# VectorE adds the directions' sum in its copy, ScalarE copies the turned input, softplus in two passes, and VectorE takes every 32nd product

**Profile.** One profiled execution on the slowest core, in us unless ns is written; L12 is line 12 of the kernel. 1 busy time (PEld: TensorE's weight loads), 2 busy tenths in 40 slices (PEclk: granted clock), 3 DMA queues, 4 the chain that ended last, 5 costly groups with the idle time before them and its releaser, 6 DMA issues. The chain is left out here.

```text
span 27346.1 us, 528123 instructions
## 1 busy us (share of the span) xinstructions
PE 24903.8 (91%) x194956; PEld 21071.1 (77%) x194956; DVE 25871.8 (95%) x25494; ACT 24532.0 (90%) x48383; POOL 22723.1 (83%) x17291
## 2 busy tenths in 40 slices
PE   3998789999999999999999999999999999999988
PEld 1776458888888888888888888888888888888877
DVE  7999989999999999999999999999999999999995
ACT  2776459999999999999999999999999999999986
POOL 0000029999999999999999999999999999999996
PEclk7999899999999999999999999999999999999999
DMA  4112223333333333333333333333333333333334
GB/s 163 49 54 77 93 97 119 119 119 119 119 118 118 119 130 134 133 134 133 135 133 133 132 133 134 134 134 134 133 133 133 132 134 134 132 135 132 134 143 164
DMA packets 1455694, 3409.69 MB, mean 125 GB/s; under 512 B 97716, under 2 KB 1148760, under 8 KB 1173464
## 3 DMA queue, kind: packets, MB, share of 16 engines
q1 hardware_dynamic: 1453144, 3375.95, 34.8%
HBM read 2921.54 MB, written 454.03 MB: 123 GB/s over the span
## 5 line engine op out<-in xcount | busy, mean ns | idle before, releaser
L1116 DVE TENSOR_TENSOR_SCAN s_h<-s_da,s_h,s_db 128x512 f32<-128x512 f32 x16256 | 19371.9, 1258 | 613.6 <-PE s_db L1019 609.1
L1151 POOL TENSOR_TENSOR s_prod<-s_h,s_cb 128x1024 f32<-128x1024 f32 x8192 | 19479.4, 2378 | 528.1 <-DVE s_h L1116 450.6
L1082 ACT ACTIVATE s_da<-s_delta,a_neg 128x512 f32<-128x512 f32 x16384 | 10855.8, 711 | 533.0 <-DVE s_h L1116 533.0
L1071 ACT ACTIVATE s_dxb<-s_dx,s_btok 128x256 f32<-128x256 f32 x24576 | 10619.2, 497 | 47.7 <-PEq L56 47.4
L1016 PE MATMUL s_db<-eye,s_dxb 128*128 128x128 f32 x49152 | 8248.0, 277 | 1472.0 <-issue 791.4
L1032 PE MATMUL s_py<-eye,s_prod 128*128 128x128 f32 x65536 | 8494.3, 273 | 10.3 <-POOL s_prod L1151 10.0
L1016 PEld LDWEIGHTS s_db<-eye,s_dxb 128*128 128x128 f32 x49152 | 5643.2, 141 | 3479.4 <-issue 2913.6
L1032 PEld LDWEIGHTS s_py<-eye,s_prod 128*128 128x128 f32 x65536 | 7432.4, 141 | 13.1 <-POOL s_prod L1151 13.1
L1019 PE MATMUL s_db<-s_bdiag,s_dx 128*128 128x128 f32 x32768 | 6338.7, 275 | 0.0
L1019 PEld LDWEIGHTS s_db<-s_bdiag,s_dx 128*128 128x128 f32 x32768 | 4951.6, 191 | 0.0
L1133 POOL TENSOR_SCALAR s_bdiag<-eye,s_btok 128x128 f32<-128x128 f32 x8192 | 3072.9, 375 | 225.9 <-POOLq L56 225.9
(11 more groups left out here) (135 smaller groups left out, 19261.2 us busy)
## 6 DMA issues: line engine op xcount, KB each, us to landing
s_cb<-c_rows SPq DMA_DIRECT2D x2048, 1024.0 KB, 4.7
s_xt<-xc_tok SPq DMA_DIRECT2D x1024, 256.0 KB, 5.3
y<-s_yt SPq DMA_DIRECT2D x1024, 256.0 KB
s_yb<-y SPq DMA_DIRECT2D x768, 256.0 KB, 5.3
xc_tok<-c_ot SPq DMA_DIRECT2D x32, 2048.0 KB, 7.5
o_y<-y SPq DMA_DIRECT2D x64, 1024.0 KB, 6.3
n_x<-in_x SPq DMA_DIRECT2D x64, 512.0 KB, 5.4
zn_t<-n_zt SPq DMA_DIRECT2D x32, 1024.0 KB, 7.3
```

The lines of the kernel that those rows point to most:

```text
L1071: last = e.activation(dxb[:, i % NDXB, j, :], dx[:, g % 2, j, :], ACT.Copy, scale=btok[:, g % 2, j, n:n + 1])
L1082: last = e.activation(da[:, i % NDA, half, :], delta[:, g % 2, half, :], ACT.Exp, scale=wts[k]["a_neg"][:, half, n:n + 1])
L1116: last = e.tensor_tensor_scan(h[:, n, half, flow], da[:, i % NDA, half, flow], db[:, i % NDB, half, flow], first, ALU.mult, ALU.add)
L1151: e.tensor_tensor(prod[:, i % NP_], h[:, n], cb[:, n, :].unsqueeze(1).to_broadcast([P, HALVES, T]), ALU.mult).then_inc(S["prod"], 1)
```

**Starting point.**

| what | value |
|---|---|
| time, median of three runs (lowest to highest) | 27349.23 us (27344.77 to 27349.94) |
| the profiled execution: its own time, its span | 27347.87 us, 27346.1 us |
| granted TensorE clock, mean | 0.986 of full speed |
| busy share of the span | TensorE 91%, VectorE 95%, ScalarE 90%, GpSimd 83% |
| busy share in 12000 to 15000 us (second direction) | TensorE 94%, VectorE 97%, ScalarE 97%, GpSimd 98% |
| DMA: moved in all, mean busy share in 12000 to 15000 us | 3410 MB, 0.38 |

**Reference program.**

```python
x = x + attention(group_norm(x))       # 256 x 256 tokens, 128 channels
x = x + scan_block(group_norm(x))

def scan_block(x, ...):                # d = 256 channels, 16 states, K = 4 directions
    xi, z = split(x @ w_in.T)
    xc = silu(depthwise_conv3x3(xi) + conv_b)
    xs = four orders of the tokens of xc: by rows, by columns, and both reversed
    dts, Bs, Cs = split(einsum('bkdl,kcd->bkcl', xs, x_proj_w))
    dts = einsum('bkrl,kdr->bkdl', dts, dt_w)
    delta = softplus(dts + dt_bias)
    # along the tokens of each direction
    h = exp(delta * A) * h + (delta * x)[..., None] * B
    y = einsum('bkdn,bkn->bkd', h, C) + D * x
    # each direction put back in the order of the tokens, the four added
    return (layer_norm(y0 + y1 + y2 + y3) * silu(z)) @ w_out.T
```

**Modification.** VectorE's copy of a tile's sum out of PSUM becomes, in directions two to four, an addition of what the directions before have summed, and TensorE's matmuls for that go away. The skip term is added in the third direction and not in the first. In the first two directions ScalarE and not VectorE copies the turned input out of PSUM, and SyncE stores it; directions three and four load it and leave the turning out. Softplus is Exp and Ln(1 + .) on ScalarE, with a minimum and maximum in one VectorE instruction, where it was Relu, Exp, Ln and a maximum; a tile is prepared in 12 stages, one less. In every second tile, VectorE does the product of the eighth step. In the output phase the statistics of a batch are finished one group of tokens earlier.

```diff
+        def own(k, t):
+
+            return xc_own[k % 2, TILES - 1 - t] if backwards(k) else xc_own[k % 2, t]
...
-                e.wait_ge(S["xc"], n)
+                if kept:
+                    e.wait_ge(S[f"xld{s}"], kept * DMA)
+                    if n > 1:
+                        e.wait_ge(S["dx"], n - 1)
+                else:
+                    e.wait_ge(S["xc"], n)
...
-        def prepare_act(e, w, g, n, stage):
+        def leave_turned(e, copy, g, n):
+
+            e.wait_ge(S["turned"], n)
+            if n >= 3:
...
-                e.activation(e1(s), pr[:, :, :], ACT.Relu, bias=w["guard"][:, 0:1], scale=-1.0).then_inc(S["relu"], 1)
+                e.activation(e1(s), pr[:, :, :], ACT.Exp).then_inc(S["exped"], 1)
             elif stage == 8:
-                e.wait_ge(S["relu"], n)
-                e.activation(e1(s), e1(s), ACT.Exp, scale=-1.0, bias=w["guard"][:, 0:1]).then_inc(S["exped"], 1)
-            elif stage == 9:
                 e.wait_ge(S["exped"], n)
                 e.activation(e1(s), e1(s), ACT.Ln, bias=1.0).then_inc(S["log"], 1)
...
-            if stage == 1:
-                e.wait_ge(S["turned"], n)
-                if skips and n >= 2:
-                    e.wait_ge(S["skipped"], n - 1)
-                e.tensor_copy(xc[:, s], pr[:, :, :]).then_inc(S["xc"], 1)
-            elif stage == 5:
+            if stage == 5:
...
-            elif stage == 10:
+            elif stage == 9:
                 e.wait_ge(S["log"], n)
                 if n >= 2:
                     e.wait_ge(S["da"], (n - 1) * D_STATE)
-                e.tensor_tensor(delta[:, s], pr[:, :, :], e1(s), ALU.max).then_inc(S["delta"], 1)
-            elif stage == 12:
+                e.scalar_tensor_tensor(out=delta[:, s], in0=e1(s), scalar=20.0, in1=pr[:, :, :],
+                                       op0=ALU.min, op1=ALU.max).then_inc(S["delta"], 1)
...
+            def kept(g):
+
+                if not backwards(place(g)[0]):
+                    return 0
+                return (g + 1) // 2 if backwards(k) else 1
 
             def load_tile(e, g):
-                if g < TILES:
-                    load(e, k, g)
+                load(e, *place(g))
+
+            def by_dve(i):
+
+                g, n = divmod(i, D_STATE)
+                return n == PROD_DVE and g % 2 == 1
+
+            dve_to = list(itertools.accumulate(by_dve(i) for i in range(STEPS)))
+
+            def multiplied(e, i):
+
+                if by_dve(i):
+                    e.wait_ge(S["prod_dve"], dve_to[i])
                 else:
-                    load(e, k + 1, g - TILES)
+                    e.wait_ge(S["prod_pool"], i + 1 - dve_to[i])
+
+            def c_loaded(e, g, q):
+                loads = g + 1 if q == CGROUPS - 1 else g
+                if loads:
+                    e.wait_ge(S[f"cl{q}"], DMA * loads)
 
             with nc.Block() as block:
                 @block.sync
                 def _(e):
                     def load_before(g):
...
+                    def load_own(t):
+
+                        if k == SKIP and t >= 2:
+                            e.wait_ge(S["skipped"], t - 1)
+                        if not backwards(k):
+                            e.wait_ge(S[f"xst{t % 2}"], DMA * ((t - 1) // 2))
+                        e.dma_start(xc[:, t % 2], own(*place(t))).then_inc(S[f"xld{t % 2}"], DMA)
+
                     load_tile(e, 1)
+                    if kept(1):
+                        load_own(1)
                     load_c(e, 0, CGROUPS - 1)
...
                         if g >= 1:
                             store(g - 1)
+                            if k:
+                                load_before(g)
                         if prepares(g + 1):
                             store_c(e, g + 1, g + 1)
+                            if not kept(g + 1):
+                                e.wait_ge(S["xc"], g + 1)
+                                e.dma_start(own(*place(g + 1)), xc[:, (g + 1) % 2]).then_inc(S[f"xst{(g + 1) % 2}"], DMA)
                             e.wait_ge(S["cstore"], DMA * (g + 1))
                         for q in range(CGROUPS):
                             if prepares(g + 1) and (q < CGROUPS - 1 or g + 1 < TILES):
-                                e.wait_ge(S["prod"], g * D_STATE + (q + 1) * GROUP)
+                                for n in range(q * GROUP, (q + 1) * GROUP):
+                                    if n == (q + 1) * GROUP - 1 or by_dve(g * D_STATE + n) or by_dve(g * D_STATE + n + 1):
+                                        multiplied(e, g * D_STATE + n)
                                 load_c(e, g + 1, q)
-                            if q == 2 and k and g + 1 < TILES:
-                                load_before(g + 1)
+                            if q == 0 and prepares(g + 2) and kept(g + 2):
+                                load_own(g + 2)
...
-                        if n == 0 and k == 0:
+                        if n == 0 and k == SKIP:
...
-                        if n == D_STATE // 2 and k:
-                            e.wait_ge(S[f"before{g % 2}"], LINES * DMA * (g // 2 + 1))
-                            for j in range(SUBS):
-                                last = e.matmul(py[:, j // 2, (j % 2) * D_INNER:(j % 2 + 1) * D_INNER], const["eye"][:, :],
-                                                yb[:, j, :], start=False, stop=False, skip_group_check=True)
-                            last.then_inc(S["added"], 1)
 
                     turn(0)
...
-                            e.tensor_copy(flat(yt[:, :, :]), flat(py[:, :, :])).then_inc(S["y"], 1)
+                            if k:
+                                e.wait_ge(S[f"before{g % 2}"], LINES * DMA * (g // 2 + 1))
+                                last = e.tensor_tensor(flat(yt[:, :, :]), flat(py[:, :, :]), flat(yb[:, :, :]), ALU.add)
+                            else:
+                                last = e.tensor_copy(flat(yt[:, :, :]), flat(py[:, :, :]))
+                            last.then_inc(S["y"], 1)
...
                         if g >= 1:
-                            e.wait_ge(S["prod"], i - D_STATE + 1)
...
                         last.then_inc(S["h"], 1)
+                        if i and by_dve(i - 1):
+                            q = i - 1
+                            c_loaded(e, g, (n - 1) // GROUP)
+                            e.wait_ge(S["h"], q + 1)
+                            if q >= NP_:
+                                e.wait_ge(S["summed"], q - NP_ + 1)
+                            e.tensor_tensor(prod[:, q % NP_], h[:, n - 1], cb[:, n - 1, :].unsqueeze(1).to_broadcast([P, HALVES, T]),
+                                            ALU.mult).then_inc(S["prod_dve"], 1)
                         if prepares(g + 1):
...
                         if i + AHEAD < STEPS:
                             scale(i + AHEAD)
+                        if by_dve(i):
+                            continue
...
                         statistics(q + AHEAD)
+                    if f == 1 and (q + 3) % BATCH == 0 and q + 3 < N:
+                        variance((q + 3) // BATCH)
                     if f == 1 and (q + 2) % BATCH == 0 and q + 2 < N:
-                        variance((q + 2) // BATCH)
-                    if f == 1 and (q + 1) % BATCH == 0 and q + 1 < N:
-                        scales((q + 1) // BATCH)
+                        scales((q + 2) // BATCH)
```

More of the change, by code:

```diff
@@ L1 @@
+import itertools
 from contextlib import ExitStack
@@ L761, in conv_phase, with scans_phase @@
         end_block(nc, sems)
-def scans_phase(nc, sems, xc_tok, c_rows, ys, wts, const):
+def scans_phase(nc, sems, xc_tok, xc_own, c_rows, ys, wts, const):
     T = BANK
@@ L775, in scans_phase @@
     STEPS = TILES * D_STATE
+    SKIP = 2
+    PROD_DVE = 7
     backwards = lambda k: k >= 2
@@ L815, in scans_phase @@
         S = signals(sems, "load0 load1 before0 before1 store0 store1 cl0 cl1 cl2 cl3 cstore "
-                          "turned xc proj low turnb btok dts relu exped log delta turnd dx "
-                          "scaled_act scaled_pool db da h prod summed added skipped y")
+                          "xst0 xst1 xld0 xld1 "
+                          "turned xc proj low turnb btok dts exped log delta turnd dx "
+                          "scaled_act scaled_pool db da h prod_pool prod_dve summed skipped y")
+        def own(k, t):
+            return xc_own[k % 2, TILES - 1 - t] if backwards(k) else xc_own[k % 2, t]
         def line(k, g, i):
@@ L834, in load_c, with prepare_pe @@
             e.dma_start(cb[:, q * GROUP:(q + 1) * GROUP, :], rows).then_inc(S[f"cl{q}"], DMA)
-        def prepare_pe(e, w, g, n, stage, alone):
+        def prepare_pe(e, w, kept, g, n, stage, alone):
             s = g % 2
-            if stage == 0:
+            if stage == 0 and not kept:
                 e.wait_ge(S[f"load{s}"], LINES * DMA * (1 if alone else (n + 1) // 2))
@@ L864, in prepare_pe @@
```

(93 more changed lines are left out.)

**Effect.** The kernel now needs 0.55% more time.

The changed kernel takes 27496.27 us (median of five runs, 27495.81 to 27501.75), the kernel before 27349.94 us: a ratio of 1.0055, 95% interval 1.0043 to 1.0066. It is slower by 0.55%, where 2% faster was forecast.

The account below looks back on a forecast made before the run. The prediction took the kernel as bound in the scans, with GpSimd, VectorE and ScalarE nearly full; savings of 128 times (1.9 + 0.8 + 0.5 + 1.2), about 560 us of 27349, gave 26800 us, range 26640 to 27010.

Parts of the forecast that it names:

- A tile takes what the busiest engine needs, plus 0.4 us of waits: Scans: no engine needs over 42.6 us per tile; with 0.4 us of waits, 43.0 us in the first and second directions.
- GpSimd's idle time comes from VectorE's two copies at the tile's start: Tile's start: VectorE puts two copies of 1.2 us between scans, and GpSimd then waits 0.74 us for a scan's output.
- A product off GpSimd saves it 2.38 us in every second tile: Scans: one product of 2.38 us leaves GpSimd in every second tile, so GpSimd needs 41.8 us per tile.
- The skip term costs 0.7 us a tile in the third direction: Third direction: 43.3 us per tile against 42.6 in the fourth, as the skip matmuls sit beside fewer other ones.
- TensorE has eight matmuls fewer, 1.89 us: Directions two to four: TensorE loses eight matmuls, 1.89 us in all.
- The output phase brings a few us: Output phase: the three moved batches of statistics are worth a few us at most.
- the durations: Scans: exit addition costs what the copy did; ScalarE's copy about the softplus pass's 1.12 us; VectorE's product about 1.29 us.
- The way to slower that I named: Scans: VectorE's product slows GpSimd's beside it, costing over 1.5 us per tile, about 27550 us; chance of slower 0.04.
- The other: Scans: 512 KB per tile stored and reloaded, queued among broadcasts of C, costs over 1.5 us per tile; slower 0.04.

**Why the prediction was wrong.**

I forecast 26800 us, faster by 2%, and 27496 us came out, slower by 0.55%. **The main cause of the slowdown** is the product that VectorE does in the eighth step of every second tile, where it makes VectorE late for the next scans: with that product back on GpSimd and nothing else changed, the kernel runs in 27256.5 us, 240 us less, and is faster than before (0.9965). The second is the skip term's place in the third direction: with its matmuls in the thirteenth step and not the first, the changed kernel runs in 27295.0 us, 201 us less. Against these stand 143 us that the first direction wins without the skip term (127 tiles at 43.77 and not 44.90 us, read with all products on GpSimd), about 20 us each in directions three and four from the rest of the change, and 97 us of the output phase.

- **A tile takes what the busiest engine needs, plus 0.4 us of waits: the step that failed.** The sum worked with busy times of 41.5 to 42.6 us, and these were near: in the second direction VectorE was busy 41.9 us of a tile (42.1 forecast), ScalarE 42.5 (42.6), GpSimd 42.3 (41.8). The waits weren't. In a tile without VectorE's product the kernel after takes 43.79 us in the second direction, as before (43.78), though VectorE and TensorE have less to do. A ring of waits across engines sets the pace at a tile's start: GpSimd's diagonal for the third step, its turning on TensorE, behind that TensorE's sum of the last product of the tile before, VectorE's exit copy (which takes that tile's sum out of PSUM), the third scan, GpSimd's third product. With the sum put ahead of the turning, and no work less anywhere, a tile fell from 43.79 to 43.35 us and the kernel, with all products on GpSimd, from 27256.5 to 27108.9 us. That is the one link that a run changed; the others are read from the program and the timeline. Of GpSimd's wait of 0.76 us a tile 0.36 us came back at another place, whose cause is open. In the third direction the swap changed nothing.
- **GpSimd's idle time comes from VectorE's two copies at the tile's start: wrong for the copy of the turned input** (the exit copy is a link of the ring). The copy of the turned input took up time in which VectorE waits for the last sum. Taken off VectorE, it left a wait of 1.71 us, and GpSimd waited 0.76 us as before. Put back, with all products on GpSimd, the time was 27252.7 against 27256.5 us: within the noise. I had taken 1.2 us a tile off VectorE for it.
- **A product off GpSimd saves it 2.38 us in every second tile: wrong, as it is busy time and not the path.** VectorE's scans wait for GpSimd's diagonals, and GpSimd makes one just ahead of the product two steps earlier, so it is at most two steps behind VectorE; having skipped a product it waited 1.21 us for the next scan. 0.83 us more went into its product beside VectorE's, and VectorE, with the product, the softplus maximum and the multiplication by x between the scans of five steps, was late for two more of GpSimd's products, by 0.65 and 0.46 us. With the product in the fourteenth step, the hold-up was the same (3.25 us against 2.37) but the tile took 43.70 and not 44.68 us, and the kernel 27246.7 us. So the place cost 0.98 us a tile. In the fourteenth step VectorE's wait ahead of its exit copy shrank from 1.72 to 0.68 us, which made room for the product; in the eighth it stayed at 1.66 us. Even from the fourteenth step the move does little more than break even, 10 us of 27256.5; no third step was tried, nor the move with the sum put ahead of the turning.
- **The skip term costs 0.7 us a tile in the third direction (43.3 against 42.6 us in the fourth), as it sits beside fewer matmuls: mis-sized.** It cost 1.5 us (45.15 us a tile against 43.66 in the fourth, with all products on GpSimd). ScalarE waited 1.4 us for the projection, which TensorE made behind those matmuls, and the decays of the next scans come after that in ScalarE's program. With the matmuls in the thirteenth step that wait was gone and the third direction's tiles took what the fourth's took, 44.10 us with VectorE's product in every second one. What I had read of the first direction, 1.1 us for the skip term, fits: without it a tile there fell from 44.90 to 43.77 us, while the second direction's stayed at 43.78.
- **TensorE has eight matmuls fewer, 1.89 us: a true saving of busy time that the time didn't show;** the second direction has them off, and its tiles without VectorE's product take what they took.
- **The output phase brings a few us: mis-sized,** it brings 97 us. The kernel before with only its statistics moved ran in 27251.7 us.
- **What was right:** the durations. The exit addition took 1.23 us, as the copy did (1.22), ScalarE's copy 1.02 us for the first softplus pass of 1.12, VectorE's product 1.20 us (1.29 forecast). The way to slower that I named, VectorE's product holding up GpSimd's, exists, at 0.83 us, but with the product in the fourteenth step a tile is no longer for it. The other, the 512 KB per tile stored and loaded again, is needed to explain nothing: with the store and without the product a tile of the second direction takes 43.79 us, as it did before the change without the store, and with the load one of the fourth takes 43.66 against 43.83.

**What to carry to other kernels.**

Where several engines are busy 95% and more in a loop with semaphores both ways, the period may be longer than the busiest engine's time, as here: follow the ring of waits through one period in the timeline, and ask of each instruction to be removed what its engine waits for right behind it, since a wait that grows by about what was removed (0.60 to 1.71 us here, for a copy of 1.20) says that little was won. Place extra work where nothing that another engine waits for stands behind it: the skip term's matmuls (1.95 us of TensorE a tile) cost 1.5 us a tile in one step and nothing in another, and VectorE's product 0.9 us and nothing.

**What the runs showed of the hardware.**

A VectorE multiplication with both inputs in SBUF (13062.80 to 13064.00 us) held up a GpSimd multiplication that began 0.22 us after it, at 13063.02: 3.20 us instead of 2.37, and 3.25 in the run with the product in the fourteenth step; over the span the mean of GpSimd's products rose from 2378 to 2404 ns. VectorE itself wasn't slowed (1.20 us). Its scans, its softplus maximum and its multiplication by x, each with one input in PSUM, had no such effect: GpSimd's products beside them took 2.35 to 2.40 us in that tile and the one before. The Trainium skill, SBUF — State Buffer, section "SBUF: two separate sides", says that a VectorE instruction with two SBUF inputs and a GpSimd instruction that reads SBUF share a pair of ports as an exclusive lock for a whole instruction, and that the later one blocks fully. By that rule GpSimd would be held until 13064.00 us, where VectorE's product ends, and end at 13066.37; the trace has 13066.22, so it agrees to 0.15 us. With the product in the fourteenth step the same sum gives 13064.18 (13060.61 + 1.20 + 2.37) and the trace has 13064.03.
